# State-space scan stage: the product of dt*x and B for two states in one VectorE instruction

**Profile.** One profiled execution on the slowest core, in us unless ns is written; L12 is line 12 of the kernel. 1 busy time (PEld: TensorE's weight loads), 2 busy tenths in 40 slices (PEclk: granted clock), 3 DMA queues, 4 the chain that ended last, 5 costly groups with the idle time before them and its releaser, 6 DMA issues. The chain is left out here.

```text
span 7139.9 us, 98968 instructions
## 1 busy us (share of the span) xinstructions
PE 6117.3 (86%) x20845; PEld 3307.4 (46%) x20845; DVE 5406.3 (76%) x12665; ACT 3404.8 (48%) x6458; POOL 4146.2 (58%) x3874
## 2 busy tenths in 40 slices
PE   4999999999996999999996788878787888787653
PEld 2444444444445888888885232323232323233221
DVE  5999999999996555566667377777777777777767
ACT  4777777777771111122221145554555555555444
POOL 3999898898990000010002167777777777777774
PEclk9999999999998999999998898989898989898755
DMA  4454444444442000000001478787878787878778
GB/s 178 166 185 178 166 169 172 166 168 166 173 151 120 0 3 0 0 0 0 0 0 58 104 198 256 215 256 219 256 218 255 219 250 223 250 223 246 228 209 291
DMA packets 418155, 1131.12 MB, mean 158 GB/s; under 512 B 61476, under 2 KB 193906, under 8 KB 376306
## 3 DMA queue, kind: packets, MB, share of 16 engines
q0 software_dynamic: 187200, 629.56, 29.8%
q1 hardware_dynamic: 230456, 496.79, 20.0%
HBM read 997.65 MB, written 128.46 MB: 158 GB/s over the span
## 5 line engine op out<-in xcount | busy, mean ns | idle before, releaser
L1216 POOL DMA_INDIRECT d_ring<-corner_table,d_idx_now x2304 | 2200.8, 955 | 877.4 <-issue 566.5
L1263 ACT ACTIVATE d_mix<-d_ring,d_w_now 128x128 f32<-128x128 f32 x2304 | 907.6, 400 | 1435.0 <-DMA d_ring<-corner_table,d_idx_now 1347.8
L936 POOL TENSOR_TENSOR X<-X 128x512 f32<-128x512 f32 x1024 | 1288.0, 1273 | 182.3 <-DVE X L974 180.5
L1552 DVE SCALAR_TENSOR_TENSOR d_acc<-d_ring,d_w_now,d_mix 128x128 f32<-128x128 f32 x2304 | 780.0, 356 | 567.5 <-ACT d_mix L1263 547.4
L274 PE MATMUL prop_ps<-prop_parts,prop_w_hi 128*128 128x512 f32 x4536 | 1180.9, 405 | 0.0
L1399 PE MATMUL d_ps_s<-small,d_mix 128*128 128x128 f32 x2304 | 601.7, 337 | 624.7 <-DVE d_mix L1552 614.3
L974 DVE TENSOR_TENSOR_SCAN X<-X,m_pB 128x512 f32<-128x512 f32 x896 | 1134.6, 1272 | 0.0
L843 PE MATMUL m_pY<-X,small 128*128 128x512 f32 x2048 | 1031.1, 600 | 30.9 <-POOL X L936 28.3
L242 ACT ACTIVATE prop_parts<-X 128x256 fp32r (+1 forms) x512 | 276.5, 541 | 1384.1 <-DVE X L298 1383.6
L274 PEld LDWEIGHTS prop_ps<-prop_parts,prop_w_hi 128*128 128x128 f32 x4536 | 823.4, 189 | 187.7
L1399 PEld LDWEIGHTS d_ps_s<-small,d_mix 128*128 128x128 f32 x2304 | 318.6, 148 | 1265.9 <-DVE d_mix L1552 872.1
(11 more groups left out here) (224 smaller groups left out, 7070.4 us busy)
## 6 DMA issues: line engine op xcount, KB each, us to landing
X<-c_scratch SPq DMA_DIRECT2D x256, 1024.0 KB, 4.9
corner_table<-d_tT SPq DMA_DIRECT2D x512, 128.0 KB
d_ring<-corner_table,d_idx_now POOLq DMA_INDIRECT x2304, 3.7
X<-in_x SPq DMA_DIRECT2D x8, 2048.0 KB, 23.3
m_res<-in_x SPq DMA_DIRECT2D x64, 256.0 KB, 4.7
x_scratch<-m_res SPq DMA_DIRECT2D x64, 256.0 KB, 2.0
X<-x_scratch SPq DMA_DIRECT2D x8, 2048.0 KB, 9.5
prop_x<-x_scratch SPq DMA_DIRECT2D x8, 2048.0 KB, 11.9
```

The source lines that it names most:

```text
L936: pool.tensor_tensor(hc[:, n % NHC, :], h[:, n, :], Cb[:, n, :], ALU.mult).then_inc(s.HC, 1)
L1216: pool.indirect_dma_start(out=ring[:, m % RING, :], out_offset=None, in_=flat, in_offset=bass.IndirectOffsetOnAxis(ap=idx_now[:, c % 2, m: ...
L1263: act.activation(R[:, k % 3, t, :], ring[:, m % RING, 0:P], ACT.Copy, scale=w_now[:, c % 2, 4 * m:4 * m + 1]).then_inc(s_r0, 1)
L1552: dve.scalar_tensor_tensor(R[:, k % 3, t + j, :] if corner == 3 else acc[:, t + j, :], ring[:, m % RING, corner * P:(corner + 1) * P], w_n ...
```

**Old kernel.**

| | before |
|---|---|
| median of 3 runs | 7144.77 us |
| the profiled execution's own time | 7142.02 us |
| its span | 7139.9 us |
| mean granted TensorE clock | 0.928 |
| PE busy | 6117.3 us (86%) |
| DVE busy | 5406.3 us (76%) |
| POOL busy | 4146.2 us (58%) |
| ACT busy | 3404.8 us (48%) |
| L964, products with B, x1024 | 696.8 us, mean 681 ns |
| L974, scans, x896 (and others at a chunk's start) | 1134.6 us, mean 1272 ns |

**Task.**

```python
A = -jnp.exp(A_log)                                   # 16 states for each of 128 channels
dA = jnp.exp(dt[..., None] * A)
dBx = dt[..., None] * Bm[:, :, None, :] * xc[..., None]
def step(h, inp):
    dA_t, dBx_t, C_t = inp
    h = dA_t * h + dBx_t
    return (h, jnp.einsum('bdn,bn->bd', h, C_t))
```

**Patch.** The product is no longer taken for one state but for a pair. It is issued before scan 0 for states 0 and 1, and before scans 1, 3, 5, ... for the two states that follow. It waits until both banks hold their B. The semaphore `s.U` rises by two with it.

```diff
-                    def product(n):
-                        m = NS * g + n
-                        after(dve, s.B, m)
+                    def products(n):
+                        after(dve, s.B, NS * g + n + 1)
                         if n == 0:
                             after(dve, s.dtx, g)
-                        dve.tensor_tensor(pB[:, n % NB, :], dtx[:, c % 2, :], pB[:, n % NB, :], ALU.mult).then_inc(s.U, 1)
-                    product(0)
+                        both = pB[:, n % NB:n % NB + 2, :]
+                        dve.tensor_tensor(both, dtx[:, c % 2, :].unsqueeze(1).to_broadcast([P, 2, CH]), both,
+                                          ALU.mult).then_inc(s.U, 2)
+                    products(0)
                     for n in range(NS):
                         m = NS * g + n
-                        if n + 1 < NS:
-                            product(n + 1)
+                        if n % 2 and n + 1 < NS:
+                            products(n + 1)
```

**After the run.** The edit cost 0.76% of the run time.

| | before | after |
|---|---|---|
| median, 8 runs each | 7145.85 us (7139.66 to 7150.85) | 7198.82 us (7193.98 to 7205.29) |
| the profiled execution's own time | 7142.02 us | 7195.49 us |
| its span | 7139.9 us | 7193.4 us |
| first to last gate (63 chunk steps) | 154.5 to 2147.7: 1993.2 us | 156.0 to 2203.5: 2047.5 us |
| PE / DVE / POOL busy between these gates | 1953.8 / 1848.5 / 1799.9 us | 1983.3 / 1822.4 / 1798.8 us |

The kernel is slower: ratio 1.0076, 95% interval 1.0065 to 1.0087. The stage of the change grew by 54.3 us between its first and last gate, and the span by 53.5: all of it is here. VectorE's busy time fell by 26 us while the stage grew by 54.

The account below looks back on a forecast made before the run. The prediction took a ring of waits between VectorE, GpSimd and TensorE, no engine alone, to bound the first layer. A delay of 0.65 us in 64 chunks added 42 us, giving 7187 us, range 7148 to 7230.

Parts of the forecast that it names:

- A ring of waits: First layer: VectorE waits for TensorE's B, GpSimd for scans until state 6; GpSimd's lag delays TensorE's sums and next B.
- the product of states 2 and 3 ahead of scan 1: Chunk start: it waits for the B of state 3; gate 0.7 us later, weighing of state 6 about 0.65 us late.
- Only VectorE's time up to scan 6 counts: In each first-layer chunk, VectorE's time from the start to scan 6 counts; its time in the rest does not.
- A double product saves at most 0.1 us: VectorE's products: a double estimated at 1.12 to 1.2 us where two singles took 1.2, at most 0.1 us saved each.
- The sum is 64 x 0.65 = 42 us: Whole kernel: the weighing of state 6 comes 0.65 us late in each of 64 chunks, 42 us in all, giving 7187 us.
- The strongest other side: TensorE and GpSimd slack swallows the late gate; shorter products save 0.3 us a chunk, giving 7125 us; chance of faster 0.10.

**Why the prediction was right, and where it was off.**

The kernel became 53 us slower (7145.9 to 7198.8 us). The main cause is one instruction: the product of states 2 and 3 stands ahead of scan 1, which was ready, and waits 1.69 us there for the B of state 3. In what follows the gate is VectorE's product of the previous chunk's sum behind scan 2; a plain step is the mean time from one gate to the next; a boundary step is one in which the loop over images jumps back, of which there are six.

**A ring of waits bounds the stage, not an engine: right for the kernel after.** Between the first and the last gate VectorE's busy time fell from 1848.5 to 1822.4 us and the stage grew from 1993.2 to 2047.5. For the kernel before it is less sure: TensorE was busy for 1953.8 of the 1993.2 us, and no run here made the stage shorter.

**The main cause, the product of states 2 and 3 ahead of scan 1, waiting for the B of state 3: right.** The forecast had the gate 0.7 us late and the weighing of state 6 0.65 us late; the trace has 0.76 and 0.66, both counted from the end of the B of state 3. With this one pair as the only double instruction, the plain step took 32.38 us in place of 31.63 and the kernel 7192.5 us in place of 7145.4: it alone gives the whole loss of a plain step. With the order and the waits of the change but single products, the kernel took 7204.6 us, so the wide instruction is not the cause. The waits are not a plain sum, though: with states 2 and 3 made single and the other seven pairs kept, the plain step still took 32.13 us and the kernel 7169.9, as the next pair, states 4 and 5, then waited 0.47 us ahead of scan 3.

**Only VectorE's time up to scan 6 counts: right for plain steps.** Two pairs alone at states 10 to 13 waited 0.66 and 0.31 us in each chunk, and the kernel took 7144.7 us beside 7142.7 (ratio 1.0004, interval 0.9994 to 1.0013). That GpSimd swallows the delay there is read from the order of its timeline and not tested by changing its load.

**A double product saves at most 0.1 us: right.** From its start to the next scan's it takes 1.13 us (1.14 where it had waited), where two singles with scans between took 0.58 each, 1.16 to 1.17. The saving is 0.04 us; two singles in a row behind a wait took 1.21, and there it is 0.07. The Trainium skill, "Vector Engine (DVE) Microarchitecture Reference", section "Measured stream behaviour on trn2", puts a streaming instruction at 1.0417 ns per column and about 75 ns fixed. An estimate from that page is 608 ns for a single and 1142 for a double. The trace agrees for the double; the single between scans has 0.58 us, so the saving is less there than the 0.075 us of the estimate.

**"The sum is 64 x 0.65 = 42 us": too small, by an omitted term.** The measured growth is 54.3 us in the stage: 0.71 x 56 = 40 in plain steps, and 6 x 2.44 = 15 in the boundary steps. The prediction treated all chunks alike. But where the loop jumps back VectorE was idle for 1.9 to 2.5 us with its inputs ready. At the one change of image that has no jump this time was missing, and the step took 32.49 us, not 34.29; so the omitted term is 6 x 1.8 = 11 us. Before the change the jump also left VectorE idle, for 1.1 to 1.5 us, but the gate then had about 1 us of waiting to spare and the step grew by nothing (31.85 with the jump, 31.86 without). After it the gate waits for nothing. The pair of states 14 and 15 has a part in it, as it keeps three scans behind the B of state 15 where two stood before: with this pair made single again the boundary steps fell to 32.49 us and the kernel took 7189.0 us; the plain steps stayed at 32.34.

**What stays open.** Why the idle time at the jump is 1.9 to 2.5 us in one kernel and less in another was not found. With states 2 and 3 made single and the pair 14, 15 kept it was 0.76 us at one jump, 0.17 at another and nothing at the other four, and the boundary steps took 32.33 us. With all pairs shifted by one state, so that neither of the two pairs exists, it was 1.95 to 2.55 us and the boundary steps took 32.69, against 31.85 for the change of image without a jump. So the two pairs together are not the only way to it. The Trainium skill, "Runtime: NRT & Kernel Launch", section "Instruction fetch mechanics", says that a taken branch out of the prefetched window stalls on fetching its target. The trace has idle time of this kind, and packets of an instruction queue around the jumps and none around the change of image without one; but they are there too where VectorE was not idle, and no run changed the jump. Also not followed up: a surplus of 0.3 us in one chunk step of each image, in the change and in the variants that keep most of its pairs, about 2 us in all.

**The strongest other side** was that TensorE and GpSimd would swallow the late gate, and that the shorter products would save 0.3 us a chunk. They did not: a gate 0.76 us late made the plain step 0.71 us longer. TensorE had only 39 us without work in the 63 steps before the change, 0.63 a step. From the gate to the weighing of state 6 the shorter products saved 0.1 us (7.94 to 7.84).

**What to carry to other kernels.**

When two small operations are merged into one, write down what the merged one has to wait for and what stands behind it in the engine's queue: here it saved 0.04 us and held back a ready scan through a wait of 1.69 us. Place such a pair where the consumer is behind, or choose the pairing so that its second input is already there: pairs two thirds through the chunk cost nothing measurable, and pairs shifted by one state gave back two thirds of the loss in a plain step. Forecast loop boundaries as a case of their own: the idle time at the jump was there before the change, and slack that the change used up had hidden it.

**What the runs showed of the hardware that was not expected.**

With the pairs shifted by one state, a VectorE scan that reads what the double product just ahead of it wrote starts 1.24 to 1.26 us after that product's start; with another scan between, as in the change, the next instruction starts after 1.13 us, 0.09 before the product's recorded end. So waiting for one's own predecessor costs about 0.12 us, three times the 0.04 us that the merge saves, and eats up all of it when the pair is placed that way. In the change only the scan of state 0 stands that way, and it started 1.35 us after its pair's product; it also waits for more than that product. The Trainium skill, "VectorE: DVE Perf Modes", section "The DRAIN you can't avoid", measured no extra cost for a semaphore behind each of a row of copies; here, where a scan waits for the product directly ahead of it, the timeline shows one.

Idle time at a loop's jump varies from kernel to kernel: 1.1 to 1.5 us before the change, 1.9 to 2.5 after it, and none at four of six jumps with states 2 and 3 made single. The profile puts some of it down to TensorE's B although that had long ended: at one jump after the change 1.92 us, with the matmul over 2.9 us before the product's start.
